# Two-layer graph network: the node phase moved from between the layers into the first layer

### What does this kernel compute?

```python
# first layer: gather by src, weight by an MLP of the edge, sum by dst
h = gelu(edge_attr_8 @ Wfc1 / np.sqrt(8.0))
h = gelu(h @ Wfc2 / np.sqrt(64.0))
w = h @ Wfc3 / np.sqrt(64.0)
mid = products(w, f[src], edge_attr_4)
mid_s, mid_v = segment_sum(mid, dst) / np.sqrt(32.0)
# node phase
alpha = mid_s @ Wa * a
x = layernorm(x + sc + alpha * (mid @ Wl2))
s, skip = x @ W_nl, x @ W_skip
# second layer: gather by dst, weight by an MLP of the edge, sum by src
w = relu(edge_attr_64 @ W_fc1) @ W_fc2
tp = products(w, s[dst], sqrt(3) * edge_attr_3 / norm(edge_attr_3))
agg = segment_sum(tp, src) / 32.0
out = layernorm(x + gate(agg @ W_out + skip))
```

### Which lines change?

Each tile of 128 nodes is now treated within the first layer, one per eight groups, as soon as the sorted edges have passed it; the check that selects the fast path also tests that the windows advance evenly enough. Tiles 0 to 22 are done so; the last two are updated after the last group, and are normalised and projected among the first pairs of the second layer. VectorE copies the finished sums of a tile to `part_a`, `part_b` and `part_c`, empties PSUM, and computes the inverse root by an integer first guess and three Newton steps; ScalarE lays out and stores the rows. The accumulator `acc_c` is 96 x 1 instead of 96 x 3 wide, filled by three additions for one. The weight loads stand in the prologue, the directions are worked out by VectorE in groups 4 to 14, the two MLP stages share a PSUM bank, and one join is left. Skip rows stay in the spent part of `acc_a` and are stored early in the second layer, where the second scatter waits for them. The general path does its tiles one by one.

```diff
+PER = 8
+STEP = P // PER
+SLACK = 3
+TIN = (NGRP - 20) // PER + 1
+TSTAGE = (NGRP - 27) // PER + 1
+LAST = NT - 2
...
+                def update(u):
+
+                    since(pe, y_done, u)
+                    pe.wait_ge(part_done, u + 1)
+                    node_sums(0, part_a[:, :, :], part_b[:, :], part_c[:, :])
...
+                def node_sums(k, a4, b, c3):
+                    to_s, to_v = ps_p[:, 161 * k:161 * k + 65], ps_p[:, 161 * k + 65:161 * k + 161]
+                    pe.matmul(to_s, a4[:, 0, :], r_s[:, 0, :], start=True, stop=False)
+                    pe.matmul(to_s, c3, r_s[0:96, 1, :], start=False, stop=True)
+                    pe.matmul(to_v, b, r_v[0:96, 0, :], start=True, stop=False)
+                    for c in range(3):
+                        last = pe.matmul(to_v, a4[:, 1 + c, :], r_v[:, 1 + c, :], start=False, stop=c == 2)
+                    last.then_inc(r_ready, 1)
+
+                def turn(u, k):
+
+                    settled(pe, x1_done, u + 1, passed)
+                    pe.transpose(ps_p[0:S, 2 * P * k:2 * P * k + P], x1b[:, k, 0:S], ident[:, :])
+                    pe.transpose(ps_p[0:96, 2 * P * k + P:2 * P * k + 2 * P], x1b[:, k, S:D], ident[:, :]).then_inc(tr_done, 1)
+
+                def project(u, k, both=0):
+
+                    pe.wait_ge(xt2_done, max(u + 1, both) if both else u + 1)
+                    since(pe, y_done, u)
+                    pe.matmul(ps_p[:, 0:S], xt2_s[:, k, :], wn_s[:, 0:S], start=True, stop=True)
...
                 def fast():
                     def step(s, j, r):
...
+                        tile = j - 2
+                        if not isinstance(tile, int) or 0 <= tile < TIN:
+                            if r == 0:
...
+                                update(tile)
+                            if r == 3:
+                                turn(tile, 0)
+                            if r == 5:
+                                project(tile, 0)
+                    split_steps(pe, NGRP, 3, step, PER, peel=3 * PER)
...
+                    since(pe, y_done, LAST)
+                    for u in range(LAST, NT):
+                        update_last(u, u - LAST)
...
+                    for c in range(3):
+                        part = acc_c[V * c:V * c + V, 0, here]
+                        last = dve.tensor_tensor(part, part, ps_g[r][V * c:V * c + V, (9 + c) * WIN:(10 + c) * WIN], ALU.add)
                     last.then_inc(acc_done, 1)
...
+                def node_parts(u):
+
+                    settled(dve, r_ready, u, passed)
+                    here = bass.ds(u * P, P)
+                    dve.tensor_copy(part_a[:, :, :], acc_a[:, :, here])
+                    dve.tensor_copy(part_b[:, :], acc_b[:, 0, here])
+                    dve.tensor_copy(part_c[:, :], acc_c[:, 0, here]).then_inc(part_done, 1)
...
+                def node_scale(u, n):
...
+                    linked(dve.tensor_scalar(tmp.bitcast(I32), var.bitcast(I32), 1, None, ALU.logical_shift_right))
+                    linked(dve.tensor_scalar(y.bitcast(I32), tmp.bitcast(I32), -1.0, float(0x5f3759df), ALU.mult, ALU.add))
+                    for _ in range(3):
+                        linked(dve.tensor_tensor(tmp, y, y, ALU.mult))
+                        linked(dve.tensor_tensor(tmp, tmp, var, ALU.mult))
+                        linked(dve.tensor_scalar(tmp, tmp, -0.5, 1.5, ALU.mult, ALU.add))
+                        linked(dve.tensor_tensor(y, y, tmp, ALU.mult))
...
+                def node_turned(u, k, both=0):
+                    dve.wait_ge(tr_done, max(u + 1, both) if both else u + 1)
+                    dve.tensor_copy(xt2_s[:, k, :], ps_p[0:S, 2 * P * k:2 * P * k + P])
+                    dve.tensor_copy(xt2_v[:, k, :], ps_p[0:96, 2 * P * k + P:2 * P * k + 2 * P]).then_inc(xt2_done, 1)
+
+                def node_rows(u, row, ready):
+                    dve.wait_ge(y_ready, u + 1)
+                    dve.tensor_copy(row, ps_p[:, 0:D]).then_inc(ready, 1)
+                    dve.tensor_copy(skip_at[:, bass.ds(u, 1), :, :].squeeze(1),
+                                    ps_p[:, D:D + OW].rearrange("p (h f) -> p h f", h=2)).then_inc(y_done, 1)
+
+                def node_staged(u, k):
+                    if k == 0:
+                        since(dve, stage_done, u)
+                    node_rows(u, yrow[:, k, :], row_ready)
...
+                        if r == 5 and (not isinstance(j, int) or 0 <= j - 1 < TIN):
+                            since(dve, acc_done, s - 1)
+                            node_parts(j - 1)
+                        tile = j - 2
+                        if not isinstance(tile, int) or 0 <= tile < TIN:
+                            if r == 0:
+                                node_update(tile, 0)
+                            if r == 1:
+                                node_scale(tile, 1)
+                            if r == 3:
+                                node_turned(tile, 0)
+                            if r == 5:
+                                node_staged(tile, 0)
+                        if isinstance(s, int) and s in extra:
+                            extra[s]()
+                    extra = {4: squares, 6: pad_rows, 12: inverse, 14: directions}
+                    split_steps(dve, NGRP, 2, step, PER, peel=3 * PER)
...
+                    tile = j * 2 + r // PER - 3
+                    if r % PER == 2 and (not isinstance(tile, int) or 0 <= tile < TSTAGE):
+                        stage(tile, 0)
...
+                    into = [(r * 2 + k + 2) % NTAB for k in range(2)]
+                    if isinstance(u, int) and u == 1:
+                        pool.wait_ge(skip_out, 16 * 2 * NC)
...
                 with dve.If(ok):
                     fast()
-                    join(1)
-                    nodes()
-                    join(2)
+                    join()
                     second_layer(None)
```

More of the change, by code:

```diff
@@ L63 @@
 NPAIR = TILES // 2
-AHEAD = 3 * FT + 1
+PER = 8
[4 more added lines that the diff above has]
+LAST = NT - 2
+ROOT_OPS = 16
+assert 2 <= TIN <= LAST and TSTAGE <= LAST
 RING5 = 4
@@ L152, in gnn_kernel @@
         ro_v = sb(top, "ro_v", [P, 2, 96])
+        r_raw = sb(top, "r_raw", [P, 5, 96])
+        r_s = sb(top, "r_s", [P, 2, 65])
+        r_v = sb(top, "r_v", [P, 4, 96])
+        zrow = sb(top, "zrow", [ZROWS, OW])
+        wn_s = sb(top, "wn_s", [S, 160])
+        wn_v = sb(top, "wn_v", [96, 2, 96])
+        pidx = sb(top, "pidx", [P, 1])
+        fst = sb(top, "fst", [P, 2, 4, FW])
+        yrow = sb(top, "yrow", [P, 2, D])
+        xt2_s = sb(top, "xt2_s", [S, 2, P])
+        xt2_v = sb(top, "xt2_v", [96, 2, P])
+        bst = sb(top, "bst", [P, 2, 6])
+        alpha = sb(top, "alpha", [P, 2])
+        x1b = sb(top, "x1b", [P, 2, D])
+        part_a = sb(top, "part_a", [P, 4, P])
+        part_b = sb(top, "part_b", [96, P])
+        part_c = sb(top, "part_c", [96, P])
+        pre = sb(top, "pre", [P, 512 + G * P * 2 + 2 * FW + 2 * P])
+        at = [0, 512, 512 + G * P * 2, 512 + G * P * 2 + 2 * FW, 512 + G * P * 2 + 2 * FW + 2 * P]
+        ea64 = pre[:, at[0]:at[1]].rearrange("p (r e) -> p r e", r=2)
+        src_bc = pre[:, at[1]:at[2]].bitcast(I32).rearrange("p (r k e) -> p r k e", r=2, k=G)
+        tabw = pre[:, at[2]:at[3]].rearrange("p (r f) -> p r f", r=2)
+        hot = pre[:, at[3]:at[4]].rearrange("p (r e) -> p r e", r=2)
+        nrm = pre[:, 0:3 * TILES].rearrange("p (k t) -> p k t", k=3)
+        dst_bc = sb(top, "dst_bc", [P, 2, P], I32)
+        dir_bc = sb(top, "dir_bc", [P, 2, P])
+        attr_in, wnz, wn_in2, wz, w_in4, rz, r_in = (
+            sem(top, n) for n in ("attr_in", "wnz", "wn_in2", "wz", "w_in4", "rz", "r_in"))
+        fst_zero, pidx_ok = sem(top, "fst_zero"), sem(top, "pidx_ok")
         passed = sem(top, "passed")
@@ new lines, in _ @@
+                sp.wait_ge(wz, 3)
+                for h in range(2):
+                    q = slice(S * h, S * h + S)
+                    sp.dma_start(wf1[q, q], t["L1_gnn_W_fc1"]).then_inc(w_in4, 16)
+                    for c, at, lo, n in WF2_PARTS:
+                        sp.dma_start(wf2[q, c, at:at + n], t["L1_gnn_W_fc2"][:, lo:lo + n]).then_inc(w_in4, 16)
+                wos, wov = t["L1_gnn_W_out_s"], t["L1_gnn_W_out_v"]
+                sp.dma_start(ro_raw[0:V, 0, :], wos[S:96, :]).then_inc(w_in4, 16)
@@ L464, in gnn_kernel @@
[L464 to L468, removed]
+            sq_done, root_done, square_done = sem(cs, "sq_done"), sem(cs, "root_done"), sem(cs, "square_done")
+            r_ready, al_done, xp_done, bs_done, mv_done = (sem(cs, n) for n in ("r_ready", "al_done", "xp_done", "bs_done", "mv_done"))
@@ L582, in _ @@
[L582 to L602, removed]
@@ L654, in load4 @@
                         load_src(g, r)
-                load_window(0, 0)
-                split_steps(sp, NGRP, 0, load4, 2, short=2)
+                    if isinstance(g, int) and g == 0:
+                        for m in range(NC - 1):
```

(193 more changed lines are left out.)

447 lines of the change are left out of this document (153 added, 294 removed).

### What does the profiler show before the change?

How to read it: one execution, slowest core, us unless ns; L and a number is a source line. 1 busy time by engine, 2 the same in 40 slices (tenths; PEclk the granted TensorE clock), 3 DMA queues, 4 the chain that set the end, 5 groups by cost and what they waited for, 6 DMA issues and landing times.

```text
span 2730.0 us, 80992 instructions
## 1 busy us (share of the span) xinstructions
PE 2610.1 (96%) x24330; PEld 2209.6 (81%) x24330; DVE 1649.8 (60%) x4264; ACT 899.7 (33%) x2015; POOL 2063.9 (76%) x1856
## 2 busy tenths in 40 slices
PE   4699999999999999979999999999999999999996
PEld 2477777777777777869999999999999999999993
DVE  5365555554655546736666666666666666666664
ACT  1111111111111111334444444444444444444442
POOL 3477777777777777448888888888888888888884
PEclk9998897987999779989999999999999999999999
DMA  4333333433333333368888888888888888888877
GB/s 133 108 106 103 104 106 101 108 103 99 112 105 101 102 101 102 136 201 142 142 144 143 144 143 142 143 143 143 144 143 142 142 144 143 144 143 142 143 128 191
DMA packets 388993, 355.59 MB, mean 130 GB/s; under 512 B 60992, under 2 KB 340928, under 8 KB 388416
## 3 DMA queue, kind: packets, MB, share of 16 engines
q0 software_dynamic: 150528, 141.40, 34.6%
q1 hardware_dynamic: 234816, 209.69, 27.1%
q10 hardware_dynamic: 3616, 4.11, 0.6%
HBM read 244.75 MB, written 135.90 MB: 139 GB/s over the span
## 4 chain that ended last, share of the span: by engine, by line
POOL 35%; issue 30%; DMA 16%; PE 12%; POOLq 1%; SPq 1%; DVE 1%; DVEq 0%; ACT 0%; ACTq 0%
POOL tab L740 19%; POOL gat L693 15%; DMA tab<-summed,sidx 13%; PE ps_g L909 4%; DMA gat<-f,gidx 2%; PE ps_w L935 2%; PE ps_h L923 1%; PE ps_h L928 1%; SPq L660 1%; PE ps_r L981 1%; POOLq L72 1%; POOLq L91 0%; DVE tc L1164 0%; DVEq L1185 0%; PE ps_w L1050 0%
## 5 line engine op out<-in xcount | busy, mean ns | idle before, releaser
L740 POOL DMA_INDIRECT tab<-summed,sidx x784 | 1218.8, 1555 | 262.9 <-issue 209.4
L693 POOL DMA_INDIRECT gat<-f,gidx x784 | 753.4, 961 | 250.7 <-issue 231.0
L1291 DVE TENSOR_TENSOR prod<-ps_w,xg 128x768 f32<-128x768 f32 x392 | 375.5, 958 | 245.5 <-PE ps_w L1050 220.1
L1062 PE MATMUL ps_o<-ro_v,prod 128*128 128x96 f32 x3136 | 478.3, 275 | 0.0
L1062 PEld LDWEIGHTS ps_o<-ro_v,prod 128*128 128x128 f32 x3136 | 413.2, 192 | 0.0
L1050 PE MATMUL ps_w<-hid,wf 64*128 64x128 f32 x4704 | 369.5, 290 | 2.0 <-ACT hid L864 2.0
L863 ACT ACTIVATE xg<-ps_x 128x768 f32<-128x768 f32 x392 | 296.4, 808 | 205.7 <-PE ps_x L1084 204.7
L1050 PEld LDWEIGHTS ps_w<-hid,wf 64*128 64x128 f32 x4704 | 294.1, 188 | 70.2 <-issue 44.6
L1071 PE MATMUL ps_d<-msg,same 128*128 128x193 f32 x1568 | 332.4, 334 | 0.7 <-ACT summed L882 0.7
L1060 PE MATMUL ps_o<-ro_s,prod 96*128 96x96 f32 x1568 | 330.1, 292 | 0.6 <-DVE msg L1302 0.6
L909 PEld LDWEIGHTS ps_g<-sel,ta 128*128 128x128 f32 x1568 | 208.6, 207 | 97.5 <-issue 62.3
(11 more groups left out here) (198 smaller groups left out, 3323.4 us busy)
## 6 DMA issues: line engine op xcount, KB each, us to landing
src_bc<-in_src_rows SPq DMA_DIRECT2D x196, 256.0 KB
tabw<-feat SPq DMA_DIRECT2D x784, 36.0 KB
ea<-in_ea SPq DMA_DIRECT2D x196, 128.0 KB
feat<-fst SPq DMA_DIRECT2D x25, 576.0 KB, 3.2
gat<-f,gidx POOLq DMA_INDIRECT x784
hot_dst<-in_dst_rows SPq DMA_DIRECT2D x98, 128.0 KB
hot_dir<-sh_rows SPq DMA_DIRECT2D x98, 128.0 KB
dst_bc<-hot_dst SPq DMA_DIRECT2D x196, 64.0 KB
```

The costliest lines, as they stand in the source:

```text
L693: pool.indirect_dma_start(out=gat[:, r % 4, k, :], out_offset=None, in_=t["f0"], in_offset=bass.IndirectOffsetOnAxis(ap=gidx[:, r // 4, at ...
L740: pool.indirect_dma_start(out=t["tabs"][into[k]], out_offset=bass.IndirectOffsetOnAxis(ap=sidx[:, r, k:k + 1], axis=0), in_=summed[:, r, k ...
L1062: last = pe.matmul(ps_o[:, k, 96 + 64 * c:192 + 64 * c], prod[:, ur % 2, k, 1 + c, :], ro_v[:, c, :], start=True, stop=True)
L1291: dve.tensor_tensor(prod[:, r % 2, :, :, :].rearrange("p k c e -> p k (c e)"), ps_w4[:, :, 0:3 * P], xg[:, r // 2, r % 2 * 2:r % 2 * 2 + 2 ...
```

### How long did it take before?

| what | value |
|---|---|
| median of 3 executions (lowest, highest) | 2748.32 us (2728.87, 2752.55) |
| profiled execution: time, span | 2731.86 us, 2730.0 us |
| busy: TensorE, VectorE, ScalarE, GpSimd | 2610.1, 1649.8, 899.7, 2063.9 us |
| granted TensorE clock, 400 to 600 us and 1600 to 2000 us | 0.86 and 1.00 |
| DMA share of the same two stretches | 0.38 and 0.81 |
| one fp32 matmul 96x96 of the page's costly groups (mean of 1568) | 292 ns |

### What was predicted before the run?

Gathers (40.3 us per eight groups) and scatters were taken to bound the layers, with a 105.4 us node phase between. Gain 96.5 less 12, or 84, less 23 and a few, about 62: 2686 us, range 2640 to 2738.

### Did it help?

Slower: a run takes 3.8% more time than it did.

| | before | after |
|---|---|---|
| median of 10 executions | 2745.4 us | 2875.2 us |
| lowest to highest | 2728.87 to 2755.31 us | 2835.85 to 2928.06 us |
| ratio, 95% interval | 1 | 1.0385 [1.034, 1.0429] |
| profiled execution: time, span | 2731.86, 2730.0 us | 2882.18, 2880.3 us |
| mean granted TensorE clock of the span | 0.955 | 0.917 |

The ratio leaves out executions far above the fastest ones, so it is smaller than the ratio of the medians; the profiled execution after is some 40 us above the four fastest, and its stretches show the mechanism rather than the exact size.

The account below looks back on a forecast made before the run.

Parts of the forecast that it names:

- 38.5 us: First layer: TensorE's time for eight groups plus one tile's 12 matmuls, 35.0 us without them, under the gathers' 40.3.
- I expect about 1 us lost per tile, 23 us in all: First layer: expected loss from doing each tile's node work inside it, set against 84 us gained.
- slack of 1.8 us per eight groups: First layer: margin by which TensorE's 38.5 us stays under the gathers' 40.3 us.
- four gather buffers absorb short lateness: First layer: buffers were to cover short delays from VectorE's 3.2 us chain, copies and extra additions.
- 84 less 23: Node phase between layers: 96.5 us removed, 12 returning, leaves 84; minus 23 us lost in the first layer.
- the few microseconds for directions and loads: Directions and prologue loads: a few more us lost, beside the 23 us.
- the strongest way to be slower: First layer: TensorE waits in every tile, clock falls in those waits; eight groups 45 us, 115 lost, about 2780 us.
- all outcomes slower by over 1%: Whole kernel: chance 0.09, against 0.82 for faster by over 1% and 0.09 for within 1%.
- VectorE's added work as such sets the pace: First layer, follow-up's rival: moving transposes leaves eight groups near 47 us, kernel 2830 us or more; no chance given.

### Why was the prediction wrong?

**The main cause.** I forecast 2686 us and a gain of about 62; the kernel became 3.9% slower. The main cause is in the first layer: once per tile of 128 nodes TensorE stood still about 2 us for VectorE's normalised rows (in program order, so the matmuls of the next group came only behind the transposes that needed the rows), and right behind most of these waits its clock fell to 1.2 GHz, so that the groups there ran at half speed (the same eight matmuls 2.02 instead of 1.13 us, mostly for 3 to 31 us, the last time for 92). The first layer, from the first to the last gather, grew by 162.4 us in the profiled execution (1002.9 to 1165.3), the whole span by 150.3 (2730.0 to 2880.3). With the transposes as late but the wait filled with matmuls whose results nobody uses, the first layer took 1020.7 us and the kernel 2731.2 us instead of 2875.2: 144.6 us of the 162.4 in these two profiled executions are the clock's; in the kernel's time it is 114 us by the two ratios to the kernel before ((1.0385 - 0.9968) x 2745). With the transposes one group later, where the rows are ready, the first layer took 1009.1 us.

**What I had right.** The gathers set the pace before (40.3 us for eight groups), and TensorE's work for eight groups and a tile of node work fits under that: I put 38.5 us, and 38.2 were measured where the clock stayed up, in the kernel with the transposes one group later.

**The step that failed.** For the node work inside the first layer I wrote "I expect about 1 us lost per tile, 23 us in all." It came to 162.4 us, 7.1 per tile (162.4 / 23). I took TensorE's slack of 1.8 us per eight groups (40.3 - 38.5) as the thing to compare the work with, and reckoned that four gather buffers absorb short lateness. Lateness by itself was indeed cheap: with the transposes as late but the wait filled, the first layer took 17.8 us more than before the change (1020.7 - 1002.9), 0.8 us per tile, the nine added matmuls included. What the step left out is the slower clock behind the wait. The trace before the change held that price: the granted clock of its first layer was already 0.86 to 0.90, and a group that takes 4.37 us at full clock takes 8.15 at half. There such falls cost little (of the 250.7 us that GpSimd was idle ahead of gathers, 231.0 were issue), since TensorE had 5.3 us of slack in eight groups (40.3 - 35.0) to catch up again. The change spent 3.2 us of that slack (38.2 - 35.0) on a tile's matmuls and added a wait in nearly every tile. The sum was also added up wrongly by a little: 84 less 23 is 61, and the few microseconds for directions and loads had to come off that too, so the terms as I wrote them give less than the 62 that I took.

**The other side that I named.** I had named this mechanism as the strongest way to be slower, at 45 us for eight groups and 2780 us, and gave all outcomes slower by over 1% a chance of 0.09. The mechanism was right, but for two parts: I let TensorE wait for the projected rows as well, and no such wait shows; and the clock fell behind the waits, not in them. Eight groups took 47.6 us on average (1165.3 / 24.5), not 45, and the kernel 2875.2 us. The chance was far too low, and the time came out higher also because other terms were wrong:

- the node phase gave back 62.8 us, not 84: from the last gather to the first scatter 126.9 us became 64.1. With the transposes later or the wait filled it became 51.0 to 54.0, which leaves 8 to 11 us that I had not counted.
- the start: I wrote "a few" microseconds for the loads in the prologue; the first gather came 23.4 us later. SyncE issued the loads one after the other from 84 to 111 us, 45 loads at 0.42 to 0.60 us each but for one of 1.52. Without 24 of them the first gather came at 97.2 us instead of 112.6. The Trainium skill ("Trainium Kernel Development and Optimization", section Key Constraints) says that DMAs issued from several engines share the same 16 DMA engines and that spreading them saves only the sequencer's issue time. Here the loads all came from SyncE, and the run without 24 of them shows that the first layer waited for their issue, 15.4 us of the 23.4; no run here issued them from another engine.
- the second layer took 24.4 us longer, which I had not thought of. It did so too with the transposes later, with the wait filled, with more VectorE work and with fewer loads (1484.5 to 1487.6 us against 1460.0), so it has nothing to do with the clock of the first layer. Part is a stop of 6.1 us behind the second pair in the changed kernel; and the median scatter took 1563 ns to issue instead of 1552, in the changed kernel and in all four others alike, 8.6 us over 784 (784 x 0.011). Why, stays open; it was not tried.

Together these explain why the change, even with the transposes one group later, only came back to the time of the kernel before (1.0009 of it): 76 us gained at the seam, and about 23 lost in the prologue, 26 in the second layer, 6 in the first layer and 4 at the end, which leaves 17 us in the profiled execution and nothing in the median.

**Of the rivals,** that VectorE's added work as such sets the pace is refuted: moved by one group with no work taken away, it cost 156.2 us less in the first layer (103 us by the ratios to the kernel before, 1.0385 and 1.0009). But where the work stands does matter. With eight more small operations in the same burst (about 0.16 us each in every tile) and the transposes still late, the kernel took 2897.9 us, since TensorE now stood still 1.75 us for the window additions behind the burst.

### What carries over to other kernels?

Before you move work into a loop whose TensorE has little slack, look for the first place where TensorE, in order, needs a result of the new chain, and count a wait there not by its length but by what the groups behind it cost at half clock (here a wait of about 2 us cost about 7 us per tile). Ask the trace for the granted clock of the stretch first: under 1.00, some of the slack is already being used to catch up. Results of a serial chain on another engine want to be asked for one more step later than seems needed, and the burst that makes them must not push back what TensorE needs next.

### What did the runs show of the hardware?

- TensorE runs at two speeds in these records: one block of eight matmuls takes 1.13 or 2.02 us, with few in between. In the changed kernel it fell to the lower behind 18 of 21 waits of about 2 us (1.55 to 2.07), but not behind three of 1.87 us; with eight more VectorE operations behind later transposes it fell at one of 1.75 us. In the kernel before it fell behind shorter ones, of 1.24 and of 0.87 us (the two lines below; the slow blocks follow until 447 and 669 us). Waits of 0.42 and 0.44 us in the kernel with later transposes were not followed by a fall. So the length of a single wait does not settle by itself whether the clock falls. The Trainium skill ("TensorE: Matmul & The Clock Gate", section "Part 1: The HAM clock gate") names two states, 1.2 and 2.4 GHz, of which the slow one is the default that activity releases; the traces agree on the two levels. How long it stayed low differed: until 708 us after one wait, until 776 us after the next.

```profile
418.01 1.13 PE L909 MATMUL ps_g<-sel,ta 128*128 128x96 f32 x8 [1.24 <-DVE acc_c L1172]
630.79 1.17 PE L909 MATMUL ps_g<-sel,ta 128*128 128x96 f32 x8 [0.87 <-DVE acc_c L1172]
```

- Matmuls without use made the kernel faster: nine per tile, 2.27 us of TensorE, took 144.6 us out of the first layer (114 us by the ratios).
- Eight small VectorE operations of about 0.16 us each in every tile made the kernel 151 us slower (2897.9 against 2746.5; 143 us by the ratios).
